# A two-layer graph network with experts: GpSimd at the barriers, normalising ahead in the second mix, first gathers ahead of the barrier

### Which function is being tuned?

```python
xn = _layernorm(x, axis=-1)
x = x + _L0_gnn_ref(xn, src, dst, edge_weight, ...) + _L0_mix_ref(xn[None], ...)[0]
x = x + _L0_ffn_ref(_layernorm(x, axis=-1)[None], ...)[0]          # 8 experts, top 1, 1024 hidden
xn = _layernorm(x, axis=-1)
x = x + _L1_gnn_ref(xn, edge_attr_64, node_vec1, src, dst, ...) + _L1_mix_ref(xn[None], ...)[0]
x = x + _L1_ffn_ref(_layernorm(x, axis=-1)[None], ...)[0]          # 16 experts, top 2, 512 hidden

def _L1_gnn_ref(h, w, snorm_n, edge_src, edge_dst, W_self, W_func, W_att):   # attention over edges
    z = h @ W_func.T
    e = leaky_relu(concat([z[edge_src], z[edge_dst], w]) @ W_att.T)
    alpha = segment_softmax(e, edge_dst)
    agg = segment_sum(alpha[:, None] * z[edge_src], edge_dst)
    ...
def _L1_mix_ref(x, Wqkv, Wout, bout):                              # k and v normalised per head
    dots = einsum('bhnd,bhne->bhde', k, v)
    return einsum('bhnd,bhde->bhne', q, dots) / n ... @ Wout.T + bout
```

### What does the change do?

POOL no longer adds to any barrier's semaphore and no longer drains there; where it needs a stage to be over it waits for the other four engines' semaphore (`p_passed`). It does so at five places: before the first edge gathers, before the first experts, before gather 16 of `e1`, before `c1` and before the second experts. SyncE and ScalarE now wait for the landing of the experts' rows that POOL waited for, and VectorE waits for POOL's addition of `bout`. The slot scatters are split anew: 94 ahead of the experts, 16 within each, and the remaining 169 in one run. `a1` computes the statistics and rows of the next turn between the steps of a turn and turns them there. The scratch of `a1` begins behind the place of the first 16 gathered tiles of `e1`, and those 16 gathers wait only for the table rows and the slots.

```diff
         def barrier(eng, key):
             n = barriers.get(key, 0)
-            if key == "pool":
-                while n in WITHOUT_POOL:
-                    n += 1
-                eng.drain().then_inc(pool_here, 1)
-            else:
-                eng.drain().then_inc(bar, 1)
-                if n not in WITHOUT_POOL:
-                    eng.wait_ge(pool_here, n + 1 - sum(w < n for w in WITHOUT_POOL))
+            eng.drain().then_inc(bar, 1)
             eng.wait_ge(bar, 4 * (n + 1))
             barriers[key] = n + 1
+        def p_passed(p, n):
+            p.wait_ge(bar, 4 * (n + 1))
...
+        AHEAD1 = 2 * TB
         c = Carver(SCR)
-        c.at = norm_end
+        c.at = AHEAD1 * ROW1
...
+        NEXT = ((), (), (0, 1), (2, 3), (4,))
         def t_a1(t):
+            for u in range(U5):
+                t_turn(t, BEFORE["a1"], 0, u, XN[:, u, :])
             for i in range(NT // U5):
-                for u in range(U5):
-                    t_turn(t, BEFORE["a1"], i, u, XN[:, i * U5 + u, :])
...
                     if u:
                         sums(u - 1)
+                    for w in NEXT[u] if i + 1 < NT // U5 else ():
+                        t_turn(t, BEFORE["a1"], i + 1, w, XN[:, (i + 1) * U5 + w, :])
...
         def v_a1(v):
+            v_norm_kept(v, BEFORE["a1"], 0)
             for i in range(NT // U5):
-                v_norm_kept(v, BEFORE["a1"], i)
                 for u in range(U5):
...
+                    if u == 0 and i + 1 < NT // U5:
+                        v_stats(v, i + 1)
+                    if u == 1 and i + 1 < NT // U5:
+                        v_rows_kept(v, BEFORE["a1"], i + 1)
...
         def p_edges1(p):
             for t in range(T1):
                 b = t // TB
+                if t == 0:
+                    for u in range(U5):
+                        p.wait_ge(S(f"a_out{u}"), landed(2 * (NT // U5)))
+                    p.wait_ge(S("slots_in"), 32)
+                if t == AHEAD1:
+                    p_passed(p, MIXED1)
...
-        GATED, EXPERT, MIXED = 106, 15, 123
-        BACK, LATER = GATED + EXPERT * NG0, EC - MIXED
+        GATED, EXPERT = 94, 16
+        LATER = GATED + EXPERT * NG0
...
             s_expert(s, m0, ...)
+            for q in range(RINGX):
+                s.wait_ge(S(f"m_out{q}"), 16 * SENTX)
             barrier(s, "sp")
...
             p_columns(p, 1, 0, GATED, slot1)
-            barrier(p, "pool")
+            p_passed(p, ROUTED0)
             p_expert(p, m0, hrow0, yt0, also=...)
-            barrier(p, "pool")
-            p_columns(p, 1, BACK, LATER, slot1)
-            barrier(p, "pool")
             p_columns(p, 1, LATER, EC, slot1)
-            barrier(p, "pool")
             p_edges1(p)
-            p.tensor_tensor(X[:, :, :], X[:, :, :], bc(boutb[0:R, :]), ALU.add)
-            barrier(p, "pool")
+            p.tensor_tensor(X[:, :, :], X[:, :, :], bc(boutb[0:R, :]), ALU.add).then_inc(S("bout_added"), 1)
+            p_passed(p, SUMMED1)
             p_c1(p)
```

More of the change, by code:

```diff
@@ L211, in gps_kernel @@
         bar = sem("engines_here")
-        pool_here = sem("pool_here")
         consts = sem("constants_ready")
@@ L226, in gps_kernel @@
         barriers = {}
-        WITHOUT_POOL = (0, 2, 3)
+        MIXED0, ROUTED0, MIXED1, SUMMED1, ADDED1, ROUTED1 = 1, 4, 7, 8, 9, 10
         def barrier(eng, key):
             n = barriers.get(key, 0)
-            if key == "pool":
-                while n in WITHOUT_POOL:
-                    n += 1
-                eng.drain().then_inc(pool_here, 1)
-            else:
-                eng.drain().then_inc(bar, 1)
-                if n not in WITHOUT_POOL:
-                    eng.wait_ge(pool_here, n + 1 - sum(w < n for w in WITHOUT_POOL))
+            eng.drain().then_inc(bar, 1)
             eng.wait_ge(bar, 4 * (n + 1))
             barriers[key] = n + 1
+        def p_passed(p, n):
+            p.wait_ge(bar, 4 * (n + 1))
         def turn(ap):
@@ L281, in v_norm_kept, with v_stats @@
         def v_norm_kept(v, b, i):
+            v_stats(v, i)
+            v_rows_kept(v, b, i)
+        def v_stats(v, i):
             for u in range(U5):
@@ L288, in v_norm_kept, with v_rows_kept @@
             k.then_inc(S("x_var"), 1)
+        def v_rows_kept(v, b, i):
             v.wait_ge(S("x_sd"), b + i + 1)
@@ L1349, in p_expert @@
                     rows_out(i, u)
-            for b in range(4):
-                p.wait_ge(S(f"m_out{b}"), 16 * (m.outs + GX * m.turns // 2))
         def t_expert(t, m):
@@ L1619, in a_a1, with row_turned @@
             seed(a, "a1_zr", "a1_kc", "a1_vc")
+            def row_turned(i, u):
+                a.wait_ge(S("x_turned"), done(BEFORE["a1"] + i, u))
+                a.copy(turned(i, u), half(u)[:, :, 0:R]).then_inc(S("x_xT"), 1)
+            a_sqrt(a, BEFORE["a1"], 0)
+            for u in range(U5):
+                row_turned(0, u)
             for i in range(NT // U5):
[L1621 to L1624, removed]
+                ahead = i + 1 < NT // U5
                 for u in range(U5):
@@ L1638, in a_a1 @@
                     a.copy(V1t[:, u % 2, :], psum[4][0:R, :]).then_inc(S("a1_vc"), 1)
+                    if u == 1 and ahead:
+                        a_sqrt(a, BEFORE["a1"], i + 1)
                     a.wait_ge(S("a1_ss"), done(i, u))
@@ L1641, in a_a1 @@
                                  ).then_inc(S("a1_sq"), 1)
+                    for w in NEXT[u] if ahead else ():
+                        row_turned(i + 1, w)
             a.wait_ge(S("a1_dt"), 1)
@@ L1724, in p_edges1 @@
                 b = t // TB
+                if t == 0:
+                    for u in range(U5):
+                        p.wait_ge(S(f"a_out{u}"), landed(2 * (NT // U5)))
+                    p.wait_ge(S("slots_in"), 32)
+                    p.sem_inc(S("holds_waits"), 1)
+                if t == AHEAD1:
+                    p_passed(p, MIXED1)
+                    p.sem_inc(S("holds_waits"), 1)
                 if t % GT1 == 0 and b >= RING1:
@@ L1955, in p_expert1 @@
                                      yoX[:, n % RINGX, :], None).then_inc(S(f"m_out{n % RINGX}"), 16)
-            for q in range(RINGX):
-                p.wait_ge(S(f"m_out{q}"), 16 * (SENTX + NG1 // RINGX))
         def tx_turned(t, n):
@@ L2069, in v_c1 @@
             seed(v, "c1_d")
+            v.wait_ge(S("bout_added"), 1)
             v.tensor_scalar(has[:, :], den[:, :], 0.0, None, ALU.is_gt)
@@ L2231, in _ @@
             p_columns(p, 0, SOON, EC, slot0)
-            barrier(p, "pool")
+            p_passed(p, MIXED0)
             p_edges0(p)
@@ L2240, in _ @@
                      also=lambda n: p_columns(p, 1, GATED + n * EXPERT, GATED + (n + 1) * EXPERT, slot1))
-            barrier(p, "pool")
-            p_columns(p, 1, BACK, LATER, slot1)
-            barrier(p, "pool")
             p_columns(p, 1, LATER, EC, slot1)
-            barrier(p, "pool")
             p_edges1(p)
-            p.tensor_tensor(X[:, :, :], X[:, :, :], bc(boutb[0:R, :]), ALU.add)
-            barrier(p, "pool")
+            p.tensor_tensor(X[:, :, :], X[:, :, :], bc(boutb[0:R, :]), ALU.add).then_inc(S("bout_added"), 1)
+            p_passed(p, SUMMED1)
             p_c1(p)
-            barrier(p, "pool")
-            barrier(p, "pool")
+            p_passed(p, ROUTED1)
             p_expert1(p)
-            barrier(p, "pool")
         @block.vector
@@ L2379, in _ @@
             barrier(a, "act")
+            for q in range(RINGX):
+                a.wait_ge(S(f"m_out{q}"), 16 * (SENTX + NG1 // RINGX))
             s_back(a, "m1", K1, yt1, 0, 2)
```

### Where does the old version spend its time?

How to read it: one execution, slowest core, us unless ns; L and a number is a source line. 1 busy time by engine, 2 the same in 40 slices (tenths; PEclk the granted TensorE clock), 3 DMA queues, 4 the chain that set the end, 5 groups by cost and what they waited for, 6 DMA issues and landing times.

```text
span 2971.3 us, 30388 instructions
## 1 busy us (share of the span) xinstructions
PE 1922.9 (65%) x8147; PEld 1480.2 (50%) x8147; DVE 1369.3 (46%) x2945; ACT 899.1 (30%) x2465; POOL 1915.2 (64%) x1882
## 2 busy tenths in 40 slices
PE   0588980177775555439990786667777656689960
PEld 0356760066653334427770453555555542678860
DVE  7645660157654442620006343566666668611108
ACT  0233320023322221202210342666666640123320
POOL 3777777677777777866766774777777741034430
PEclk6788995578787777559995788788888878589985
DMA  4110000244443332122311001333433450189962
GB/s 155 27 27 2 2 2 1 84 137 141 134 127 100 101 101 31 50 76 92 129 55 47 16 20 45 101 103 103 104 101 104 102 46 18 55 278 326 327 224 108
DMA packets 120067, 282.60 MB, mean 95 GB/s; under 512 B 49686, under 2 KB 61821, under 8 KB 110447
## 3 DMA queue, kind: packets, MB, share of 16 engines
q0 software_dynamic: 75328, 138.94, 18.5%
q1 hardware_dynamic: 43288, 135.52, 13.2%
q10 hardware_dynamic: 1300, 6.40, 0.5%
HBM read 246.60 MB, written 34.13 MB: 94 GB/s over the span
## 4 chain that ended last, share of the span: by engine, by line
PE 38%; POOL 22%; DVE 12%; DMA 11%; issue 11%; DVEq 3%; POOLq 2%; ACT 1%; SPq 0%; ACTq 0%; PEldq 0%
POOL slot L807 19%; PE bank L1881 8%; PE bank L874 6%; DMA SCR<-tab,slots 5%; PE bank L1386 4%; PE bank L1376 4%; PE bank L1869 3%; DMA SCR<-in_L_ffn_w 3%; POOL SCR L842 2%; PE bank L1976 2%; PE bank L1987 2%; POOLq L235 2%; PE bank L1590 2%; PE bank L1595 1%; DMA xnT<-hrow,idxX 1%
## 5 line engine op out<-in xcount | busy, mean ns | idle before, releaser
L807 POOL DMA_INDIRECT slot<-rec,place x782 | 819.8, 1048 | 293.3 <-issue 241.7
L1728 POOL DMA_INDIRECT SCR<-tab,slots x440 | 435.2, 989 | 165.5 <-issue 118.8
L842 POOL DMA_INDIRECT SCR<-tab,slots x416 | 434.8, 1045 | 133.8 <-issue 101.2
L874 PE MATMUL bank<-SCR 128*125 128x256 f32 x832 | 295.0, 516 | 321.5 <-DMA SCR<-tab,slots 291.5
L874 PEld LDWEIGHTS bank<-SCR 128*125 128x125 f32 x832 | 203.8, 258 | 403.0 <-issue 280.9
L890 DVE TENSOR_TENSOR AGG<-AGG,bank 125x256 f32 x416 | 175.3, 421 | 259.0 <-PE bank L874 232.0
L1881 PE MATMUL bank<-SCR,WD 128*125 128x258 f32 x880 | 265.5, 459 | 16.4 <-DVE AGG L1783 15.9
L862 ACT ACTIVATE SCR<-SCR,slots 128x125 f32<-128x125 bf16 x416 | 126.0, 386 | 378.2 <-DVE SCR L850 378.2
L1881 PEld LDWEIGHTS bank<-SCR,WD 128*125 128x125 f32 x880 | 193.4, 233 | 77.6 <-issue 29.6
L1869 PE MATMUL bank<-ident,WD 125*128 125x125 f32 x440 | 101.2, 401 | 167.4 <-DVE WD L1774 167.4
L1783 DVE SCALAR_TENSOR_TENSOR AGG<-AGG,SCR,bank 125x258 f32 x220 | 106.2, 483 | 175.8 <-PE bank L1881 174.3
(11 more groups left out here) (332 smaller groups left out, 3813.5 us busy)
## 6 DMA issues: line engine op xcount, KB each, us to landing
SCR<-in_L_ffn_w SPq DMA_DIRECT2D x80, 1024.0 KB, 7.7
SCR<-tab,slots POOLq DMA_INDIRECT x856, 2.8
slot<-rec,place POOLq DMA_INDIRECT x782, 2.1
XN<-in_edge_attr SPq DMA_DIRECT2D x48, 256.0 KB, 3.1
hrow<-XN SPq DMA_DIRECT2D x10, 625.0 KB
SCR<-yt ACTq DMA_DIRECT2D x10, 625.0 KB
tab<-SCR SPq DMA_DIRECT2D x25, 126.0 KB
X<-in_x SPq DMA_DIRECT2D x1, 3125.0 KB
```

What stands on the lines that cost most here:

```text
L807: p.indirect_dma_start(table, bass.IndirectOffsetOnAxis(ap=place[0:lanes, c:c + 1], axis=0), rec[0:lanes, c, :], None).then_inc(S(f"sent{q ...
L842: p.indirect_dma_start(g0[:, u, :], None, tab0, bass.IndirectOffsetOnAxis(ap=slots_[:, t, 1:2].bitcast(I32), axis=0)).then_inc(S(f"rows_in ...
L874: t.matmul(psum[2 + n % 4][0:R, 0:D], sel[:, n % RING0, :], g0[:, n % RING0, :], start=True, stop=True).then_inc(S("e0_sum"), 1)
L1728: p.indirect_dma_start(g1[:, t % (RING1 * TB), :], None, tab1, bass.IndirectOffsetOnAxis(ap=slots_[:, t, 1:2].bitcast(I32), axis=0)).then_ ...
```

### How long did it take before?

| what | value |
| --- | --- |
| median of three runs | 2984.46 us (2983.94 to 2989.35) |
| the profiled execution: time, span | 2973.07 us, 2971.3 us |
| busy TensorE, VectorE, ScalarE, POOL | 65%, 46%, 30%, 64% |
| chain that ended last, by engine | TensorE 38%, POOL 22%, VectorE 12%, DMA 11%, issue 11% |
| largest line of that chain | POOL, slot scatters (L807), 19% |
| one undisturbed slot scatter, gap to the next | 0.97 us, 0.30 us |
| one first-layer expert on TensorE (eight from 1325.3 to 1561.9 us) | 29.6 us |

### What was expected?

The prediction took POOL's issue of scatters and gathers to bound the kernel, with only its idle time to win. From 2984.5 us it took 57 for earlier gathers and 2 at the last barrier: about 2926 us, range 2904 to 2948.

### Did it help?

New time over old: 0.9772, so faster.

The changed kernel takes 2920.35 us (median of four runs, 2910.32 to 2922.78) against 2986.9 us for the kernel before in the same comparison: a ratio of 0.9772, with a 95% interval of 0.9758 to 0.9786. That is 66.5 us less by the medians; the two profiled executions differ by 62.7 us of span (2971.3 and 2908.6).

The account below looks back on a forecast made before the run.

Parts of the forecast that it names:

- POOL sets the pace and its work is fixed, so only its idle time can be won: First edge sum to second's end: POOL issues every scatter and gather, about 1.27 us apiece; only its idle time is winnable.
- The experts start some 24 us earlier: Barrier behind routing: with 94 scatters instead of 106 POOL is through at about 1281 us, starting the experts some 24 us earlier.
- 24 POOL instructions per expert instead of 23: Experts: POOL's 30.6 us per expert against TensorE's 29.6, absorbed by POOL's waits at the first and last experts.
- The 169 scatters end near 1772 us: Behind the experts, from near 1539.5 us: 68 us for the first 42 scatters, 1.29 us each for the other 127.
- The slower scatters beside a denser VectorE: Scatters competing with VectorE: named among the likelier misses, without a size or chance of its own.
- Normalising ahead takes about 8 us from each of four turns: Second mix: 190 us unchanged, shortened at each turn's first step, which waits 8.95 us; ends near 1765, before the scatters.
- 1606 at the latest: Start of the second mix: VectorE's work ahead of it, ended at 1629.6 us before, no longer held until 1647.
- The way to slower that was named: Statistics ahead of value scaling delay 25 mix steps by 2.3 us, 57 us; experts add 9: 2991 us; slower chance 0.02.
- Gathers near 1780, 57 us earlier: First edge gather of the second layer: slots land and reload in 7.4 us after the last scatter; 1780 instead of 1837.9.
- 2 us at the last barrier: Last barrier, after the edge stage: gives about 2 us more.
- The edge stage shifts whole: Second layer's edge stage: no POOL idle beyond the issue gap, so it moves earlier unchanged in length.
- The early gathers add little: Start of the second edge stage: the 16 early gathers gain little, since the slots now come last; no size given.

### Why was the prediction right?

The change makes the kernel 66.5 us faster (2986.9 to 2920.35 us), and the cause is idle time of POOL. Between the second layer's first slot scatter and its first edge gather POOL executes 455 instructions in both kernels, busy for 485.2 and 482.5 us; its idle time beyond the issue gap of 0.30 us fell from 83.23 to 15.87 us, by 67.4, and the stretch from 702.5 to 635.2 us, by 67.3. Of the 67.4 us, 10.1 were its stop at the barrier behind the routing, 15.8 its two stops at the barriers around the adding back, 15.8 its waits for the experts' rows and 25.6 its wait before the first edge gather. Everything behind the first edge gather takes 1133.4 us in both traces. With the barriers and the split of the scatters changed alone the kernel took 2929.7 us, 53.4 us under the kernel before; with the mix and the early gathers changed alone it took 2953.78 us, 29.3 us under it.

Step by step:

- *POOL sets the pace and its work is fixed, so only its idle time can be won.* Right, by these sums. The busy shares over the whole span would have pointed elsewhere: TensorE 65%, POOL 64%. The Trainium skill (Perfetto Trace Analysis, "Optimization Strategy") advises, where a kernel has several regimes, to find the gaps of the engine that limits the regime in question; here the trace agrees, since 67.4 us of such gaps account for the 67.3 us. The same page of the Trainium skill ("GPSIMD Engine Instruction") says to time this engine by the spacing of the starts of its instructions instead of their reported length. The trace bears that out for the sum: a scatter reports 0.97 us, but the starts are 1.27 us apart.
- *The experts start some 24 us earlier, since POOL no longer holds the barrier behind the routing.* Right: VectorE went on at 1281.6 instead of 1305.4 us, 23.7 us earlier, and POOL's first row gather came at 1285.2 instead of 1306.4. With the old split (106 scatters ahead of the experts) and the new barriers VectorE is released just as early, but POOL asks for the rows only at 1299.6.
- *24 POOL instructions per expert instead of 23 are absorbed by POOL's waits.* Right: its waits for the experts' rows shrank from 25.5 to 9.7 us in all, and from the first row gather to the end of the last output scatter it took 253.6 instead of 257.3 us. That scatter ended at 1538.7 us; forecast were 1539.5.
- *The 169 scatters end near 1772 us: 68 us for the 42 beside VectorE, 1.29 us for each of the rest.* Right: the 42 took 67.8 us and the rest 1.28 us each, and they ended at 1769.0. The slower scatters beside a denser VectorE, named as the likelier miss, did not come.
- *Normalising ahead takes about 8 us from each of four turns, so the mix ends near 1765 and falls behind the scatters.* This step missed. The mix lasts 178.7 instead of 190.6 us (from VectorE's first instruction in it to the end of its last copy), 12 us less and not 32, and ended at 1774.5 us, level with the landing of the slots (1774.2). That it did not become the limit is in part luck, since a second miss went the other way: the mix began at 1595.8 us and not at the "1606 at the latest" of the sum. The sum moved it by the 24 us of the experts alone; the adding back ahead of it was also freed of the 9.1 us that POOL's drain behind the experts took. And where a mix does run over, the early gathers cover it: with the mix put back as before and these gathers kept, it ended 9 us after the first gather had begun, and the kernel took 2921.7 us. The way to slower that was named, 2.3 us more for each of the 25 steps, did not come, as the mix got shorter.
- *Gathers near 1780, 57 us earlier, and 2 us at the last barrier.* The gather came at 1775.2, 62.7 us earlier: the scatters ended 3 us earlier than forecast, and the reload of the slots took 6.2 us instead of the 7.4 of layer one. The row that gave the 7.4 us also held a drain of POOL: in the changed kernel that same gap of layer one is 5.3 us. The last barrier gave 1.9 us. The sum of 2926 us lies 6 us from the median; the gain was forecast as 59 us and measured as 66.5.
- *The edge stage shifts whole.* Right within its spread: from the first edge gather to the end both traces take 1133.4 us, and those of five variants of the kernel 1132.8 to 1139.6.
- *The early gathers add little, since the slots come last.* Right for the kernel as changed: with these gathers put back behind the barrier it took 2917.05 us. Put back together with the normalising they do count: the idle time before the first edge gather is then 16.4 instead of 6.2 us.

Why the mis-sized step was mis-sized shows where a turn ends. Timeline of TensorE in the kernel before, from the last full step of a turn to the second product of the next:

```profile
1678.06 1.06 PE L1576 MATMUL bank<-SCR 125*128 125x128 f32 x8
1682.28 2.08 PE L1576 MATMUL bank<-SCR 125*128 125x128 f32 x8 [3.16 <-DVE SCR L1663]
1685.49 3.08 PE L302 MATMUL bank<-ident,XN 125*128 125x125 f32 x10 [1.13 <-DVE XN L293]
1688.36 1.93 PE L1585 MATMUL bank<-WD,xnT 128*125 128x258 f32 x4
1690.08 2.73 PE L1590 MATMUL bank<-WD,xnT 128*125 128x512 f32 x4
```

The same place in the changed kernel:

```profile
1628.42 1.05 PE L1580 MATMUL bank<-SCR 125*128 125x128 f32 x8
1629.31 0.38 PE L306 MATMUL bank<-ident,XN 125*128 125x125 f32 x2
1632.64 2.08 PE L1580 MATMUL bank<-SCR 125*128 125x128 f32 x8 [2.95 <-DVE SCR L1677]
1634.51 1.93 PE L1589 MATMUL bank<-WD,xnT 128*125 128x258 f32 x4
1636.23 3.08 PE L1594 MATMUL bank<-WD,xnT 128*125 128x512 f32 x4
```

The wait for the normalised rows (1.13 us) and the ten turning matmuls (3.08 us) are gone from this place, but the turning went into the steps, where it costs about 0.4 us for two tiles. What stays is the larger wait: TensorE takes its instructions in order, and the turn's last sum, which stands ahead of the next turn's products, needs VectorE's scaling of V (2.95 us). From the last full step's sum to the next product it was 10.3 us and is 6.1 us, and by an estimate from these rows about 1 us of that went into the steps: some 3 us per turn, not 8. The 8.95 us of idle time of VectorE, from which the 8 us were taken, were not a wait for normalised rows, which VectorE makes itself and had ready just before. It waits there for TensorE and ScalarE to bring the first step's products, and it still does, for 9.58 us.

The granted clock of TensorE has a share in these 12 us that was not separated: in the rows above the eight products of one sum (L1580) take 1.05 us at 1.00 and 2.08 us at 0.50. At the four changes of turn it was down at 0.50 for 34.1 us in all in the kernel before and for 17.1 us in the changed one. With the same mix and the early gathers but the barriers as before it was down there for 10.2 us, and the mix took 173.9 us, 5 us less than in the changed kernel; that the clock alone makes these 5 us is not shown.

### What carries over to other kernels?

Where one engine issues all irregular transfers in order, add up its busy time, its issue gaps and its longer idle times over the stretch that it limits: the work hardly moves, so the idle column is the budget of every change, and two changes that shorten the same wait do not add. Let such an engine wait for others, but do not make others wait for it where they need nothing that it has done since. Before crediting the removal of a wait, look at what else stands ahead of the instruction that waits: the same idle time can have a second cause, which then ends last.

### What did the runs show of the hardware?

- A drain of POOL behind indirect transfers is not free, and its length varies. In the kernel before, POOL's last scatter ahead of the experts ended at 1296.3 us and VectorE was released at 1305.4, 9.1 us later, with its routing long done; behind the 42 scatters the same took 3.8 us (1643.2 to 1647.0), and behind the experts' output scatters, once they had landed, the drain alone took 9.1 us in the first layer (1565.5 to 1574.6) and 1.9 us in the second. What the drain waits for was not tried.
- Slot scatters slow down beside VectorE's work after the experts, from 0.97 to as much as 2.04 us; the first 42 took 68 us against 53 at 1.27 each. The Trainium skill (SBUF — State Buffer, "Who interferes with whom") names a cause that fits: some VectorE instructions lock the port through which GpSimd writes its descriptors. No run here separates which instruction does it.
- TensorE's clock falls at most changes of turn in the mix, but not at all of them. In the changed kernel the granted clock was 1.00 from 1612 to 1629 us; it fell within the wait of 2.95 us and was 0.50 from 1631.8 to 1638.6, and the four K products of the next turn's first step took 3.08 us instead of 1.88. At the third of the four changes TensorE waited just as long (2.95 us, until 1697.8), and the clock stayed at 1.00 from 1692 to 1706. By the Trainium skill (TensorE: Matmul & The Clock Gate, "What's actually happening") there are two levels, 1.2 and 2.4 GHz; the 0.50 and 1.00 here agree with that.
